# Retention's value products in four column groups at once, with eight score buffers and a unit distance of three, then five steps

**Trace summary.** The page is one execution under the profiler, slowest core; times in us unless marked ns, Lnnn a source line. Parts: engine busy times, 40 slices in busy tenths (PEclk is TensorE's granted clock), DMA queues, the critical chain, the costliest instruction groups (busy, mean ns, idle before and its releaser), DMA issues.

```text
span 294.0 us, 5232 instructions; the slowest of 8 cores (287.3 to 294.0 us)
## 1 busy us (share of the span) xinstructions
PE 242.9 (83%) x2010; PEld 135.8 (46%) x2010; DVE 184.0 (63%) x395; ACT 136.3 (46%) x263; POOL 65.7 (22%) x125
## 2 busy tenths in 40 slices
PE   0679998499686999669965589999998998999792
PEld 0335787357533577545652222233333333344692
DVE  1497854742356685553554699799999999420135
ACT  2122125134112113414533215799997997864830
POOL 4660000331091000055204112112123123120013
PEclk9999998569976899958995755699999999997998
DMA  6920000000000000000026610000100100100002
GB/s 164 330 89 0 3 2 0 0 0 2 0 1 0 0 2 3 0 0 2 0 59 155 163 53 7 2 7 5 31 15 4 34 14 3 31 13 1 2 0 72
DMA packets 6553, 9.35 MB, mean 32 GB/s; under 512 B 896, under 2 KB 5760, under 8 KB 6400
## 3 DMA queue, kind: packets, MB, share of 16 engines
q1 hardware_dynamic: 5664, 8.22, 10.4%
q10 hardware_dynamic: 864, 0.79, 1.2%
HBM read 4.29 MB, written 0.52 MB: 16 GB/s over the span
## 4 chain that ended last, share of the span: by engine, by line
PE 59%; DVE 24%; ACT 9%; issue 3%; DMA 2%; POOL 1%; ACTq 1%; POOLq 0%; DVEq 0%; SPq 0%
DVE mx L1120 9%; PE bank L655 7%; PE bank L638 6%; PE bank L501 6%; PE bank L557 6%; PE bank L466 5%; PE bank L454 5%; PE bank L564 4%; DVE xh_a L180 4%; PE bank L617 4%; PE bank L488 3%; ACT prob_a L854 3%; DMA pack<-first 2%; PE bank L578 2%; PE bank L483 2%
## 5 line engine op out<-in xcount | busy, mean ns | idle before, releaser
L1120 DVE TENSOR_REDUCE mx<-bank 128x2 f32<-128x512 f32 x128 | 78.4, 681 | 5.3 <-PE bank L617 5.1
L854 ACT ACTIVATE prob_a<-bank 128x512 f32<-128x512 f32 x128 | 67.5, 619 | 6.8 <-PE bank L638 6.8
L617 PE MATMUL bank<-k_rows,q_rows 32*128 32x256 bf16 x256 | 47.5, 305 | 4.0 <-DVE mx L1120 4.0
L638 PE MATMUL bank<-q_rows,k_rows 32*128 32x256 bf16 x256 | 40.2, 285 | 4.0 <-DVE mx L1120 3.1
L655 PE MATMUL bank<-prob_a,v_ones 128*8 128x256 f32 x512 | 41.8, 402 | 0.3 <-ACT pv_s L863 0.2
L638 PEld LDWEIGHTS bank<-q_rows,k_rows 32*128 32x128 bf16 x256 | 12.2, 93 | 35.5 <-ACT prob_a L854 28.2
L1064 DVE TENSOR_TENSOR scratch<-bank,pack 128x512 f32<-128x512 f32 x32 | 20.2, 683 | 12.5 <-PE bank L454 12.3
L483 PE MATMUL bank<-pack,xh_a 128*128 128x128 f32 x40 | 8.2, 341 | 21.3 <-DVE xh_a L180 21.3
L501 PE MATMUL bank<-hT_a,pack 128*128 128x512 f32 x32 | 21.7, 827 | 3.1 <-ACT hT_a L771 3.1
L172 POOL TENSOR_TENSOR var<-mv,eps 128x4 f32<-128x4 f32 x10 | 2.0, 200 | 97.2 <-DVE mv L165 97.2
L617 PEld LDWEIGHTS bank<-k_rows,q_rows 32*128 32x128 bf16 x256 | 15.5, 97 | 11.8 <-DVE mx L1120 9.5
(11 more groups left out here) (118 smaller groups left out, 347.8 us busy)
## 6 DMA issues: line engine op xcount, KB each, us to landing
q_rows<-part_a SPq DMA_DIRECT2D x12, 128.0 KB, 2.4
pack<-third SPq DMA_DIRECT2D x1, 1286.0 KB, 12.9
pack<-fourth SPq DMA_DIRECT2D x1, 909.0 KB, 14.8
pack<-second SPq DMA_DIRECT2D x1, 901.0 KB, 9.5
k_rows<-part_a ACTq DMA_DIRECT2D x6, 128.0 KB, 3.2
k_rows<-part_a SPq DMA_DIRECT2D x6, 128.0 KB, 2.4
pack<-first SPq DMA_DIRECT2D x1, 580.0 KB, 6.3
x<-x SPq DMA_DIRECT2D x2, 256.0 KB, 4.8
```

What stands on the lines that cost most here:

```text
L617: m = nc.tensor.matmul(A_BANK[(a * QUADS + j) % 3][:, i * L:(i + 1) * L], head(q_rows[u], j)[:, t, q0:q0 + P], head(k_rows[u], j)[:, t, s ...
L638: m = nc.tensor.matmul(B_BANK[n % 3][:, i * L:(i + 1) * L], head(k_rows[u], j)[:, t, k0:k0 + P], head(q_rows[u], j)[:, t, s * L:(s + 1) * ...
L854: nc.scalar.activation(prob_a[T % 2][:, b_head(f)].rearrange("p k q -> p (k q)"), B_BANK[n % 3][:], ACT.Exp, scale=AE ** -0.5).then_inc(b_ ...
L1120: nc.vector.tensor_reduce(mx[a // TILES][:, :, a % TILES, j], A_BANK[(a * QUADS + j) % 3][:].rearrange("p (q k) -> p q k", q=2), AX.X, ALU ...
```

**Timings so far.**

| | before |
|---|---|
| time, median of 3 runs | 293.62 us (292.62 to 303.34) |
| profiled execution, its own time | 295.81 us |
| its span (slowest core; all cores 287.3 to 294.0) | 294.0 us |
| TensorE matmuls, busy | 242.9 us (83%) |
| VectorE busy | 184.0 us (63%) |
| ScalarE busy | 136.3 us (46%) |
| GpSimd busy | 65.7 us (22%) |
| chain that ended last | TensorE 59%, VectorE 24%, ScalarE 9% |
| value products (L466) in that chain, 16 to 160 us | 10.8% |
| score products (L454) in that chain, same stretch | 9.8% |

**Task.**

```python
# per layer, 8 heads of width 16, D = decay matrix (zero above the diagonal)
Q = _apply_xpos(einsum('bld,hde->bhle', X, Wq), ...);  K = _apply_xpos(einsum('bld,hde->bhle', X, Wk), ...)
V = einsum('bld,hdv->bhlv', X, Wv)
scores = einsum('bhle,bhme->bhlm', Q, K) * D
Y = einsum('bhlm,bhmv->bhlv', scores, V)
Yn = (Y - mean(Y)) * rsqrt(var(Y) + EPS) * gn_w + gn_b        # per head
Y = (silu(X @ W_G) * Yn) @ W_O + X
X = gelu(layernorm(Y) @ ffn_w1 + ffn_b1) @ ffn_w2 + ffn_b2 + Y
```

**Change tried.**

`times_v` now takes a whole sequence (four blocks, one for each group of 32 output rows) in one call, at steps 17 and 21, where it took two blocks at steps 15, 17, 19 and 21. For each chunk and head parity, the four groups follow one another, where two did. To hold all the blocks, there are eight score buffers and not four, so VectorE's wait for a free buffer never applies within a layer. Unit 1 now runs three steps behind unit 0 in steps 0 to 17 and five steps behind in steps 18 to 41. Arithmetic and instruction counts of the products stay as they are. The later stages' `prepare` pieces keep their distance `LAG`.

```diff
--- before.py
+++ after.py
@@ -43,7 +43,7 @@
 RH, RE = 8, 16
 ROWS = 32
 GROUPS = P // ROWS
-BLOCKS = 4
+BLOCKS = 8
 SCORES = SPU * GROUPS
 
 
@@ -70,12 +70,14 @@
 PROJECT, ROTATE = (6, 7), (7, 8)
 V, G, KEEP_V, TANH, EVEN, ODD = 8, 8, 9, 9, 10, 9
 TURN_K, KEEP_K, GATE, STATE, KEEP_S = 10, 11, 10, 11, 13
-PAIR_0, PV_AFTER = 12, 3
+PAIR_0, TIMES_V = 12, (17, 21)
 CROSS, SQUARE, KEEP_Y, VAR, DEVIATION, ROOT_Y, SPREAD, Z = 22, 23, 24, 24, 25, 26, 27, 28
 O, RES, ROOT_2, APPLY_2, TURN_2, SCALE_2 = 29, 30, 31, 32, 33, 35
 F1, F2, SUM, STEPS = 36, (37, 38, 39, 40), 41, 42
 
 LAG = 4
+
+LAGS = ((0, 3), (18, 5))
 
 PREP_AT = 0
 PREP_STEPS = 5
@@ -110,7 +112,8 @@
             pieces.append((l * STEPS + s, ("retention", 0, l, s)))
     for l in range(LAYERS):
         for s in range(STEPS):
-            pieces.append((l * STEPS + s + LAG, ("retention", 1, l, s)))
+            lag = [n for at, n in LAGS if at <= s][-1]
+            pieces.append((l * STEPS + s + lag, ("retention", 1, l, s)))
     for u in range(UNITS):
         for k in range(PREP_STEPS - u):
             pieces.append((LAYERS * STEPS + u * LAG + PREP_AT + k, ("prepare", u, k)))
@@ -345,8 +348,8 @@
         def norm_no(l, second=0):
             return 2 * l + second + 1
 
-        def pair_at(s, after=0):
-            i, odd = divmod(s - PAIR_0 - after, 2)
+        def pair_at(s):
+            i, odd = divmod(s - PAIR_0, 2)
             return [i] if 0 <= i < SCORES // 2 and not odd else []
 
         def rows_of(g):
@@ -456,13 +459,13 @@
                         if c == SC - 1:
                             m.then_inc(s_mm[u], 1)
 
-            def times_v(u, l, p):
-
-                pe.wait_ge(s_masked[u], l * SCORES + 2 * p + 2)
+            def times_v(u, l, s):
+
+                pe.wait_ge(s_masked[u], l * SCORES + GROUPS * (s + 1))
                 for c in range(SC):
                     for o in range(2):
-                        for i in (2 * p, 2 * p + 1):
-                            s, g = divmod(i, GROUPS)
+                        for g in range(GROUPS):
+                            i = GROUPS * s + g
                             t = nc.tensor.matmul(B(u, Y_BANK)[rows_of(g), s * L + c * P:s * L + (c + 1) * P],
                                                  v_pad[u][:, SC * s + c, 2 * g + o], prob[u][:, i % BLOCKS, c, o],
                                                  start=(s, c, o) == (0, 0, 0), stop=(c == 0 and o == 1),
@@ -526,10 +529,10 @@
                     pe.wait_ge(odd_done, n)
                 for p in pair_at(s):
                     scores(u, l, p)
-                for p in pair_at(s, PV_AFTER):
-                    if p == 0:
+                if s in TIMES_V:
+                    if s == TIMES_V[0]:
                         pe.wait_ge(state_done, n)
-                    times_v(u, l, p)
+                    times_v(u, l, TIMES_V.index(s))
                 if s == CROSS:
                     cross(u, l)
                 if s == VAR:
@@ -1059,7 +1062,7 @@
                     for i in (2 * p, 2 * p + 1):
 
                         if i >= BLOCKS:
-                            dve.wait_ge(pv_mm[u], l * (SCORES // 2) + (i - BLOCKS) // 2 + 1)
+                            dve.wait_ge(pv_mm[u], l * SPU + (i - BLOCKS) // GROUPS + 1)
                         dve.wait_ge(s_mm[u], l * SCORES + i + 1)
                         nc.vector.tensor_tensor(prob[u][:, i % BLOCKS].rearrange("p c o t -> p (c o) t"),
                                                 B(u, SCORE_BANK[i % 3])[:].rearrange("p (b t) -> p b t", t=P),
```

**Estimate beforehand.** It took TensorE, without a gap in retention's score phase, as the bound until VectorE's masks bind. From 293.6 us it took 6.6 (value products) and 4 (new distances) and added 1.5 (waits): 284.5 us, range 279.5 to 290.5.

**After the run.** Slower: a run takes 3.7% more time than it did.

The changed kernel takes 306.4 us (median of 5 runs, 305.24 to 306.59) against 294.36 us before (median of 5, 292.62 to 303.34): a ratio of 1.0374, 95% interval 1.0307 to 1.0441. It is slower by 12 us, where 284.5 us had been forecast.

A forecast was written before the change was run, and what follows sets the result against it.

The forecast's parts named there:

- The value products get cheaper by 24 ns a record, 6.6 us in all: Retention's value products: 30 ns a further record where 54 were, with half as many drains; 3.3 us a layer, 6.6 in both.
- This shortens the path: Retention's score phase: TensorE busy 10.00 of 10 us, so nearly all of the 6.6 us saved should reach the end.
- That term: Score phase: value products waiting for four masks, less work between unit 1's first score pairs, last ones nearer their masks; 1.5 us added.
- The new distances give 3 us at the border of the layers and 1 us at the start: Border and layer 0's start: unit 0's normalisation ahead of unit 1's residual sum, unit 1's ahead of unit 0's rotation; 4 us less.
- The strongest way to the other side: Each layer: mask waits exceed the 3.3 us saved, the clock drops, the moved order gives nothing; about 297 us, no separate chance.

**Why the prediction was wrong.**

The forecast was 284.5 us, 10 us faster; the measured time is 306.4 us, 12 us slower. **The main cause of the slowdown is TensorE's clock in the score phase.** Moving the first value products of a unit from step 15 to step 17 leaves TensorE for a while with score products of 32 rows, a few short products and waits (busy 2.53 of 3 us on the slowest core), its granted clock falls from 1.00 to 0.50 ahead of the first value product, and the dense work behind runs at half speed: 24 records of scores in 4.93 us, not 3.04. It happens on some cores and layers and not on others; the one core that keeps its clock in both layers takes 291.0 us, those that lose it in both take 302.8 to 304.6 us, and the slowest core is the time. The value products in their new place and in four column groups, with unit 1 four steps behind as before, took 306.1 us where the kernel before took about 297 us in the same session. It is the place and not the groups: with two column groups in the new place the cores' median was 297.3 us, with four 298.2 us, and 290.0 us in the kernel before. And with two extra TensorE products put where the early value products had stood, the whole change took 299.4 us.

**Beside it stands a second cause, which has eaten the gain.** With unit 1 three steps behind, VectorE's normalisation of unit 1 starts together with three GpSimd memsets and takes 8.42 us in each layer of the slowest core, instead of 3.21 and 3.89 us before (1.11 us with nothing beside it). With the memsets moved into the score phase the whole change takes 285.35 us, against 289.39 us for the kernel before with the same move; a core that keeps its clock then takes 274.5 us, 16.5 us less than the one such core of the change. This move gives back more than the added products do, but about 7 us of it is a loss that the kernel before had too, and the low clock of layer 1 went with it. The two costs do not add up: the later value products without the new distances took 306.1 us, the new distances alone 300.2 us, and both together 306.4 us.

Point by point:

- *The value products get cheaper by 24 ns a record, 6.6 us in all: right.* 27 ns for each further record after, 54 ns before. Between the kernel with the new distances alone (cores' median 296.7 us, clock up) and the change's one core with its clock up (291.0 us) lie 5.7 us.
- *This shortens the path, for TensorE has no gap in the score phase: right only while the clock holds.* The step took TensorE's rows at full clock as given, and asked only whether the gaps that come with the later products cost their own length; for them, 1.5 us was added to the time. As waits they cost 0.2 to 0.4 us each, and through the clock 6 to 8 us in a layer. That term was mis-sized by a factor of about nine for the slowest core: 304.6 - 291.0 = 13.6 us.
- *The new distances give 3 us at the border of the layers and 1 us at the start: wrong in sign.* One half came true: TensorE's wait of 1.88 us for unit 0's normalised rows is gone. But its wait for unit 1's rows grew from 2.45 to 7.09 us. The forecast saw that unit 1's normalisation stood behind unit 0's rotation and took 3.89 us, and counted on its earlier place. It did not ask why four instructions of 0.34 us take 3.89. They were being held by the memsets already; before the change they started within the second of three memsets, and starting them earlier only made them wait for the whole of all three. The new distances alone, with the old value products, make the cores slower by 6.7 us.
- *The strongest way to the other side, waits for masks of more than 3.3 us a layer in which the clock drops, with 297 us: right in naming the clock, wrong in its price.* TensorE's wait for masks ahead of the first value product was 0.41 us and not over 3.3 us; the loss came behind it, in a row that is busy 3.00 of 3 us at half the clock, and on the slowest core in both layers. The memsets were left out.

The Trainium skill bears on both causes. Its page "SBUF — State Buffer", under "Who interferes with whom", says that VectorE and GpSimd share one pair of SBUF ports as an exclusive lock, that whoever issues first has it for the whole instruction, and that a `tensor_scalar` in a two-port mode wants it while an operation on PSUM with one SBUF input does not. The traces agree on both sides: one `tensor_scalar` from SBUF to SBUF took 7.84 us and ended when the last memset was over, and masks that read PSUM and one SBUF operand took 0.63 us each with the same memsets beside them. The lock held for longer than one instruction: the VectorE instruction did not get in between the three memsets. The Trainium skill's page "TensorE: Matmul & The Clock Gate", Part 1, says that the low clock is the default and activity lifts it; the traces agree in that added TensorE work kept 1.00 where without it 0.50 was granted.

What stays open. Why one core or layer is hit and its neighbour with the same instructions is not (70 and 144 records in the same 9 us) was not tried. What it is about the stretch that brings the clock down was not told apart either. A short wait by itself does not do it: with the added products in the whole change, TensorE still waited 0.41 us for VectorE's mask and was busy 2.59 of 3 us, and the clock held; whether it is the small share of the array that 32-row products use, or how long the stretch lasts, no run shows. The eight score buffers were not timed alone; with them and the added products the clock held. And why the clock held in layer 1 on all eight cores once the memsets were moved, although the order in the score phase was that of the change, is not shown.

**What to carry to other kernels.**

Before moving dense TensorE work later, look at what is left in its place: a phase at full clock may hang on it, and then the price is not the gap but everything behind it at half speed, so read the granted clock and the records per microsecond and not the busy share. Do it for all cores, since the time is that of the slowest of the eight. When a row is longer than its instructions (four of 0.34 us in 3.89 us), find what holds it before counting on a new place for it; here a float32 `tensor_scalar` from SBUF to SBUF took 7.84 us beside GpSimd's memsets, while masks that read PSUM took 0.63 us each beside the same memsets, so keep the first kind apart from them. And time the halves of a combined change apart: here each half lost for a reason of its own (306.1 and 300.2 us alone), which the whole hid.

**What the hardware showed that was not expected.**

- Adding about 4 us of TensorE work whose result is thrown away made the changed kernel 7 us faster (306.4 to 299.4 us).
- A `tensor_scalar` that takes 0.34 us alone took 7.84 us beside three memsets in a row (3.51, 3.51 and 0.95 us), and ended only after the third.
- The clock fell and then stayed at 0.50 while TensorE was busy 3.00 of 3 us, for 9 us and more in layer 1 of the slowest core.
